# The second graph layer's edge attention in one gathering pass, with a running maximum over groups of 16 tiles

### Which function is being tuned?

```python
def _L1_gnn_ref(h, adj, direction, W_forward, W_reverse, attn_forward):
    h_fwd = h @ W_forward.T
    h_rev = h @ W_reverse.T
    src, dst = (adj[0], adj[1])
    messages = h_fwd[src] * direction[:, 0:1] + h_rev[src] * direction[:, 1:2]
    scores = jnp.einsum('ef,hf->eh', messages, attn_forward[0])
    scores = jax.nn.leaky_relu(scores, negative_slope=0.2)
    exp_scores = jnp.exp(scores - scores.max(axis=0, keepdims=True))
    sum_exp = jax.ops.segment_sum(exp_scores, dst, num_segments=N)
    norm = exp_scores / (sum_exp[dst] + 1e-10)
    outs = [jax.ops.segment_sum(messages * norm[:, hd:hd + 1], dst, num_segments=N) for hd in range(H)]
    return jnp.stack(outs, axis=1).reshape(N, -1)
```

### What does the change do?

The projection stores one table of 136 words a row, in place of the two. The scores, the softmax and the attention are one stage. Each row is gathered once, into 32 slots (two groups) in place of 16. For each group of 16 tiles VectorE forms scores, leaky ReLU and the maximum of each partition; TensorE transposes the four maxima, VectorE reduces them and updates the largest so far, and TensorE spreads the result to all partitions. ScalarE takes the exponentials against that running maximum. At the start of each group the block of `A` that is being filled, and its denominators, are multiplied by the exponential of the old maximum less the new one; a table `refs` keeps the maximum that each block was last brought to, and the guard of 1e-10 is scaled by it at the end. ScalarE now scales both halves of a message; VectorE adds them for 8 tiles at a time, builds 8 one-hot matrices in one instruction, and weighs two tiles in one instruction. Block numbers are read into registers four at a time.

```diff
-def score_edges(nc, S):
...
-def attend_edges(nc, S):
+def attend_edges(nc, S):
...
             def _(pool):
-                gather(pool, S, rec, RW, S.rows128, G, IB, s_rows, s_msg, s_index)
+                pool.sem_inc(s_scored, 2)
+                with pool.Fori(0, STEPS // 2) as i:
+                    for q in range(2):
+                        for h in range(2):
+                            g, at, slot = i * 2 + q, i * (2 * U) + q * U + h * HALF_, q * U + h * HALF_
+                            pool.wait_ge(s_scaled, at + HALF_)
+                            pool.wait_ge(s_scored, g + 1)
+                            pool.tensor_copy(IB[:, slot:slot + HALF_].unsqueeze(2),
+                                             rec[:, bass.ds(at, HALF_), 0:1]).then_inc(s_index, 1)
+                            settle(pool, s_index, g * 2 + h + 1, S, S.scrap)
+                            for b in range(slot, slot + HALF_):
+                                pool.indirect_dma_start(G[:, b, :], None, S.rows136,
+                                                        bass.IndirectOffsetOnAxis(ap=IB[:, b:b + 1], axis=0)).then_inc(s_rows[b], 16)
...
+                def scale(i, q):                                     # ScalarE
+                    g = i * 2 + q
+                    for b in range(U):
+                        t = g * U + b
+                        if b % HALF_ == 0:
+                            act.wait_ge(s_msg, g * 2 + b // HALF_ + 1)
+                        act.wait_ge(s_rows[q * U + b], gathered + i * 16 + 16)
+                        act.activation(msg[:, q * U + b, :], G[:, q * U + b, 0:F1], ACT.Copy, scale=word(S.rec_d, RW, t, 2))
+                        act.activation(other[:, b, :], G[:, q * U + b, F1:2 * F1], ACT.Copy,
+                                       scale=word(S.rec_d, RW, t, 3)).then_inc(s_scaled, 1)
+                def exponentials(i, q):
+                    act.wait_ge(s_neg, i * 2 + q + 1)
+                    act.activation(fac[q], dif[q], ACT.Exp)
+                    for h in range(HEADS1):
+                        last = act.activation(prob[q][:, :, h:h + 1], score[q][:, :, h:h + 1], ACT.Exp, bias=neg[q][:, h:h + 1])
+                    last.then_inc(s_exp, 1)
+                def probabilities(i, q):
+                    g = i * 2 + q
+                    act.wait_ge(s_exp, g + 1)
+                    for h in range(2):
+                        act.wait_ge(s_mm, g * U + h * HALF_ + HALF_)
+                        act.copy(R[:, h * HALF_:(h + 1) * HALF_, D:D + HEADS1],
+                                 prob[q][:, h * HALF_:(h + 1) * HALF_, :]).then_inc(s_prob, 1)
...
+                def scores(i, q):                                    # VectorE
+                    g = i * 2 + q
+                    for b in range(U):
+                        dve.wait_ge(s_rows[q * U + b], gathered + i * 16 + 16)
...
+                    dve.tensor_tensor(fwd, rows[:, :, P:P + HEADS1], spread(d0, shape), ALU.mult)
+                    st.then(dve.tensor_tensor(rev, rows[:, :, P + HEADS1:W1], spread(d1, shape), ALU.mult))
+                    dve.sem_inc(s_scored, 1)
+                    st.then(dve.tensor_tensor(score[q], fwd, rev, ALU.add))
+                    st.then(dve.scalar_tensor_tensor(score[q], score[q], 0.2, score[q], ALU.mult, ALU.max))
+                    st.then(dve.tensor_tensor(score[q], score[q], spread(cols(pen, g * U, U).unsqueeze(2), shape), ALU.add))
+                    dve.tensor_reduce(top[q], score[q].rearrange("p t n -> p n t"), AX.X, ALU.max).then_inc(s_top, 1)
+                def maxima(i, q):
+                    dve.wait_ge(s_turn, i * 2 + q + 1)
+                    st.then(dve.tensor_reduce(some, ps[0:HEADS1, 4, 0:P], AX.X, ALU.max))
+                    st.then(dve.tensor_tensor(largest, largest, some, ALU.max))
+                    dve.tensor_scalar(diag, S.ident[0:HEADS1, 0:HEADS1], largest, None, ALU.mult).then_inc(s_diag, 1)
+                def everywhere(i, q):
+                    dve.wait_ge(s_all, i * 2 + q + 1)
+                    st.then(dve.tensor_scalar(neg[q], ps[:, 5, 0:HEADS1], -1.0, None, ALU.mult))
+                    dve.tensor_tensor(dif[q], neg[q], neg[1 - q], ALU.subtract).then_inc(s_neg, 1)
+                def messages(i, q, h):
...
+                    dve.tensor_tensor(hot[:, h * HALF_:(h + 1) * HALF_, :], spread(S.iota.unsqueeze(1), [P, HALF_, P]),
+                                      spread(rec[:, bass.ds(at, HALF_), 1:2], [P, HALF_, P]), ALU.is_equal)
+                    dve.wait_ge(s_scaled, at + HALF_ + 2 * U)
+                    st.then(dve.tensor_tensor(m, m, other[:, h * HALF_:(h + 1) * HALF_, :], ALU.add))
+                    dve.sem_inc(s_msg, 1)
+                def rescale(i, q):
...
+                    dve.tensor_tensor(rows, rows, spread(fac[q].unsqueeze(2), [P, HEADS1, F1]), ALU.mult)
+                    dve.tensor_tensor(a[:, D:D + HEADS1], a[:, D:D + HEADS1], fac[q], ALU.mult)
+                    st.then(dve.tensor_copy(view3(cols(refs.rearrange("p n h -> p (n h)"), n * HEADS1, NB * HEADS1), HEADS1),
+                                            spread(neg[q].unsqueeze(1), [P, NB, HEADS1])))
+                def weigh(i, q, k):
+                    slot = q * U + 2 * k
+                    shape = [P, 2, HEADS1, F1]
+                    dve.tensor_tensor(R[:, 2 * k:2 * k + 2, 0:D].rearrange("p t (h f) -> p t h f", h=HEADS1),
+                                      spread(msg[:, slot:slot + 2, :].unsqueeze(2), shape),
+                                      spread(prob[q][:, 2 * k:2 * k + 2, :].unsqueeze(3), shape), ALU.mult).then_inc(s_ready, 1)
+                def add(i, q, k):
...
+                    dve.wait_ge(s_mm, pair * 2 + U + 2)
+                    dve.wait_ge(s_acc, pair + 4)
+                    dve.tensor_tensor(a, a, ps[:, k % 4, 0:AW], ALU.add).then_inc(s_acc, 1)
+                def step(i, q, last):
+                    load_nodes(i, q, 0); rescale(i, q)
+                    weigh 0, weigh 1, weigh 2, add 0, weigh 3, add 1
+                    scores(i + q, 1 - q)
+                    messages(i, q, 1)
+                    weigh 4, add 2, weigh 5, add 3
+                    load_nodes(i, q, 1)
+                    maxima(i + q, 1 - q)
+                    weigh 6, add 4, weigh 7, add 5
+                    everywhere(i + q, 1 - q); messages(i + q, 1 - q, 0)
+                    add 6, add 7
...
+                def step(i, q, last):                                # TensorE
+                    pairs(i, q, 0, 4)
+                    turn(i + q, 1 - q)
+                    pairs(i, q, 4, 6)
+                    everywhere(i + q, 1 - q)
+                    pairs(i, q, 6, 8)
...
     project(nc, S, "L1gin", S.A, normalised(S, S.rstd), 0, width, W, copied, 0,
-            stores=[(0, P, S.rows128), (P, width, S.rows8)])
-    score_edges(nc, S)
+            stores=[(0, width, S.rows136)])
     attend_edges(nc, S)
```

More of the change, by code:

```diff
@@ L977, in _ @@
                     finish(dve, t, pr(t), out[:, t % 2, :], step).then_inc(s_fin, 1)
-def score_edges(nc, S):
+def attend_edges(nc, S):
+    W1 = P + 2 * HEADS1
+    HALF_ = U // 2
+    STEPS = NT // U
     take = buffers(S.T)
[L984 to L987, removed]
+    G, IB, pen = take(2 * U, W1), take(1, 2 * U)[:, 0, :].bitcast(I32), take(1, NT)[:, 0, :]
+    fwd, rev = take(U, HEADS1), take(U, HEADS1)
+    score, prob = [take(U, HEADS1) for _ in range(2)], [take(U, HEADS1) for _ in range(2)]
+    top, neg, dif, fac = ([take(1, HEADS1)[:, 0, :] for _ in range(2)] for _ in range(4))
+    refs = take(2 * NB, HEADS1)
+    largest, some, diag = take(1, 1)[0:HEADS1, 0, :], take(1, 1)[0:HEADS1, 0, :], take(1, HEADS1)[0:HEADS1, 0, :]
+    late = take(NB, HEADS1)
+    msg = S.CW[:, 0:2 * U * F1].rearrange("p (b n) -> p b n", b=2 * U)
+    other = S.CW[:, 2 * U * F1:3 * U * F1].rearrange("p (b n) -> p b n", b=U)
+    take = buffers(S.H)
+    hot, R = take(U, P), take(U, AW)
     rec = view3(S.rec_d, RW)
-    with Phase(nc, "l1score") as ph:
+    ps = S.ps
+    with Phase(nc, "l1attend") as ph:
         s_rows, gathered = S.rows_gathered, S.gathered
-        S.gathered += LOOPS * 16
-        s_index = ph.sem("indices_copied")
-        s_done, s_dve = ph.sem("tiles_scored"), ph.sem("vector_step")
+        S.gathered += STEPS // 2 * 16
+        s_index, s_scored, s_scaled, s_msg, s_dve = (ph.sem(n) for n in (
+            "indices_copied", "group_scored", "tiles_scaled", "messages", "vector_step"))
+        s_top, s_turn, s_diag, s_all, s_neg, s_exp = (ph.sem(n) for n in (
+            "partition_maxima", "maxima_transposed", "maxima_spread", "maxima_everywhere", "maxima_negated", "exponentials"))
+        s_prob, s_ready, s_mm, s_acc = (ph.sem(n) for n in (
+            "probabilities_copied", "rows_weighted", "tiles_multiplied", "pairs_added"))
+        s_last, s_fine = ph.sem("last_factors"), ph.sem("last_factors_ready")
         with nc.Block() as block:
@@ L996, in _ @@
```

(192 more changed lines are left out.)

### Where does the old version spend its time?

One profiled execution on the slowest core, in us unless ns is written; L12 is line 12 of the kernel. 1 busy time (PEld: TensorE's weight loads), 2 busy tenths in 40 slices (PEclk: granted clock), 3 DMA queues, 4 the chain that ended last, 5 costly groups with the idle time before them and its releaser, 6 DMA issues. The chain is left out here.

```text
span 13441.1 us, 200236 instructions
## 1 busy us (share of the span) xinstructions
PE 9905.2 (74%) x44077; PEld 6197.7 (46%) x44078; DVE 6362.7 (47%) x16881; ACT 3691.0 (27%) x13921; POOL 5811.7 (43%) x7482
## 2 busy tenths in 40 slices
PE   7970288887810027764949999999988867969966
PEld 6860166655510013333635555555545544624444
DVE  7860177733410037772127777777766660110022
ACT  1110055521200013331215555555544431100011
POOL 4887688730057767771022323232357751010010
PEclk9999699998955556656975555555567768989978
DMA  3210012231000011132320000000023333234422
GB/s 124 77 57 4 13 42 79 93 112 49 10 8 3 3 20 50 50 45 72 110 65 1 1 1 1 1 1 1 1 63 100 100 62 114 101 114 139 133 79 91
DMA packets 713533, 736.58 MB, mean 55 GB/s; under 512 B 145797, under 2 KB 627770, under 8 KB 712146
## 3 DMA queue, kind: packets, MB, share of 16 engines
q1 hardware_dynamic: 556594, 528.65, 12.1%
q0 software_dynamic: 156832, 206.64, 7.2%
HBM read 581.94 MB, written 263.98 MB: 63 GB/s over the span
## 5 line engine op out<-in xcount | busy, mean ns | idle before, releaser
L492 POOL DMA_INDIRECT T<-node_rows,T x3328 | 3197.1, 961 | 969.9 <-issue 904.3
L1124 PE MATMUL ps<-T 128*128 128x264 f32 x1664 | 822.2, 633 | 1425.8 <-DVE T L1096 1420.7
L1124 PEld LDWEIGHTS ps<-T 128*128 128x128 f32 x1664 | 418.8, 287 | 1828.6 <-DVE T L1096 1828.4
L150 POOL DMA_INDIRECT edges_by_destination<-stage x782 | 1121.8, 1434 | 222.5 <-issue 221.3
L1235 DVE TENSOR_REDUCE T<-ps 128x8 f32<-128x1024 f32 x832 | 1018.9, 1225 | 402.3 <-PE ps L1307 402.3
L488 POOL CAST T<-rec_d 128x8 int32 x416 | 88.9, 214 | 2396.6 <-DVE T L1217 1665.9
L1307 PEld LDWEIGHTS ps<-T 8*128 8x128 bf16 x6656 | 635.9, 135 | 696.6 <-issue 696.6
L939 PE MATMUL ps<-T,H 128*128 128x512 f32 (+1 forms) x2100 | 816.4, 550 | 141.9 <-DMA T<-dense 141.9
L1290 PE MATMUL ps<-H,T 128*128 x1664 | 902.5, 645 | 0.3 <-issue 0.3
L1304 PE MATMUL ps<-T 128*128 128x512 bf16 x1664 | 880.2, 631 | 0.7 <-ACT T L1348 0.7
L808 POOL TENSOR_SCALAR CW<-iota,tab 128x128 f32<-128x128 f32 x1472 | 872.1, 614 | 4.6
(11 more groups left out here) (415 smaller groups left out, 18374.9 us busy)
## 6 DMA issues: line engine op xcount, KB each, us to landing
dense<-A SPq DMA_DIRECT2D x1472, 128.0 KB
T<-dense SPq DMA_DIRECT2D x600, 256.0 KB, 2.8
CW<-in_L_w SPq DMA_DIRECT2D x108, 1024.0 KB, 8.1
T<-node_rows,T POOLq DMA_INDIRECT x3328, 2.5
A<-key_rows SPq DMA_DIRECT2D x56, 896.0 KB
T<-tokens SPq DMA_DIRECT2D x54, 512.0 KB, 4.3
outputs<-A SPq DMA_DIRECT2D x54, 512.0 KB, 2.9
edges_by_destination<-stage POOLq DMA_INDIRECT x782, 2.1
```

Of the source, the lines that this page charges most:

```text
L150: pool.indirect_dma_start(table, bass.IndirectOffsetOnAxis(ap=slots[:, b:b + 1], axis=0), stage[:, b * width:(b + 1) * width], None).then_ ...
L492: pool.indirect_dma_start(G[:, b, :], None, table, bass.IndirectOffsetOnAxis(ap=IB[:, b:b + 1], axis=0)).then_inc(s_rows[b], 16)
L1124: pe.matmul(S.ps[:, b // 2 % 4, 0:AW], hot[:, b % 8, :], R[:, b % 8, :], start=(b % 2 == 0), stop=(b % 2 == 1)).then_inc(s_mm, 1)
```

### How long did it take before?

| what | us |
|---|---|
| median of 3 runs | 13439.64 |
| lowest and highest | 13438.77, 13439.71 |
| the profiled execution, its own time | 13442.93 |
| span of its one core | 13441.1 |
| busy: TensorE, VectorE, GpSimd, ScalarE | 9905.2, 6362.7, 5811.7, 3691.0 |

### What was expected?

GpSimd's gather issue was taken as the bound: 21.8 x 52 = 1134 us, plus 45 for the ends, gives 1179 against 2245 before. That saves 1066, for 12374 us, 8 in 10 between 12310 and 12500.

### What happened to the run time?

The edit saved 7.7% of the run time.

The changed kernel took 12406.59 us (median of 4 runs, 12396.93 to 12407.95) against 13439.67 us before. The ratio is 0.9229, with a 95% interval from 0.9213 to 0.9245: 1033 us less.

The account below looks back on a forecast made before the run.

Parts of the forecast that it names:

- The bound: In the merged stage, GpSimd's issue of gathers sets the pace, 21.0 to 21.5 us per 16 tiles, hardly depending on row width.
- GpSimd's floor: In the merged stage, one gather pass of 52 groups at 21 us, as in the stages before: 1092 us.
- The surcharge for VectorE and TensorE: In the merged stage, about 0.8 us a group added because both come close to GpSimd's 21 us, in fixed order.
- TensorE's 20 us: TensorE's time a group in the merged stage: 2 x 2 matmuls at 0.63 us, up to 2.5 us a pair.
- The ends: Filling and draining the merged stage's pipeline, from last rows landed through maximum, exponentials and 16 tiles: about 45 us.
- The way to slower: In the merged stage, the running maximum stops gathering and computing overlapping: 21 + 22.5 us a group, 13502 us; slower: 0.015.

### Why was the prediction right, and where a term was off?

The main cause of the 1033 us is that GpSimd issues 832 gathers fewer. With a useless second gather of 8 words put behind each gather of the new kernel, and the table of 8 words stored again for it, one run took 13429.79 us: 1023 more than without it, and within 8 us of the kernel before (13437.55 in the same series). What else the change did, from the running maximum to the merged instructions, left it no more than these 8 us faster. The running maximum is what makes one pass over the rows enough. The merging was not needed to keep VectorE below GpSimd's pace: with the one-hots and the weighing done tile by tile the kernel took 12348.63 us, 58 less than with both merged.

**The bound, right.** The prediction said that gathering sets the pace before and after, and that a row's width hardly matters. In the new stage the gathers waited 0.6 us for other engines while VectorE waited 254 us for rows. With rows of 128 in place of 136 words the kernel took 12397.43 us, 9 less, and the runs of the two kernels overlap (12393.26 to 12405.86 and 12396.93 to 12407.95). The time, 12406.59 us, is 33 over the predicted 12374 and inside the range of 12310 to 12500.

**GpSimd's floor, too low.** The step "GpSimd's floor is that of the stages before, 52 x 21 = 1092 us" was mis-sized: the gathering took 1171 us, 22.5 for each of the 52 groups of 16 tiles. The gathers kept their number and became 1046 ns long, in place of 948 in the stage that gathered 8 words and 971 in the one that gathered 128. The 21 us a group were close to the first of these stages (1090 us); 98 ns times 832 are 82 us, and the gathering exceeded the floor by 79. This is not a wait, so no view of waits shows it; it lies in the length of GpSimd's own instruction, and only the timeline beside VectorE's explains it.

The change had given VectorE longer operations with two tensors in SBUF: one-hots of 128x1024 at 1.23 us, where before they were 128x128 at 0.29 us with one tensor, and weighing of 128x512 at 0.69 in place of 128x256 at 0.42. In the trace of the new kernel the 85 gathers that began inside such a one-hot took 1439 ns in the mean, the 202 inside the weighing 1102, the 127 inside the addition to the accumulator, which reads one tensor from SBUF and one from PSUM, 945, and the 286 that began while VectorE was idle 952. The first two groups hold 74 of the 85 us by which all gathers together exceed 944 ns each. With the one-hots built by single-operand instructions the mean gather fell to 1022 ns and the kernel took 12373.04 us; with the weighing cut to single tiles as well, 992 ns and 12348.63 us. The same short one-hots with two tensor operands gave 1054 ns and 12405.03 us. That run and the one with a single operand differ by 26 us of gathering, but only 6 of them lie in gathers that began inside the one-hots; the rest comes from where in VectorE's other instructions the gathers began.

The Trainium skill, "SBUF — State Buffer", section "Who interferes with whom", states that a VectorE instruction with two SBUF inputs contends with a GpSimd instruction that reads SBUF, and that the pair of ports which the two engines share is an exclusive lock. The trace agrees with it: 1439 and 1102 ns beside instructions with two tensors in SBUF, 945 beside one with a tensor in PSUM. The same section reports that a probe saw no DMA held up by such an instruction, and infers that building the descriptors takes the write side of the pair alone; for these gathers, whose row numbers lie in SBUF, the measurement says otherwise. No run here shows the port itself.

**The surcharge for VectorE and TensorE, wrong.** The prediction put VectorE at 18 to 19 us a group plus stalls, TensorE at 20, said that they "come close and follow each other in a fixed order", and added 0.8 us a group. With half of the gathers left out (one run, 12158.59 us) the other engines ran at their own pace, 18.1 us a group, stalls between them included, where the changed kernel took 22.7. They had 4.6 us of room, and the surcharge should have been nothing. TensorE's 20 us came from 633 ns for each matmul, but matmuls overlap: already in the stage before, 1664 of them kept TensorE busy for 822 us, 15.8 a group. In the new stage one took 522 ns, with the granted clock at 0.75 in place of 0.61, and they filled 590 us, 11.3 a group. VectorE was busy for 14.8 us a group. The 0.8 us stood in for the longer gathers by luck: 52 x 0.8 = 42 us against the 79 us by which the gathering exceeded its floor of 1092.

**The ends, slightly too dear.** Filling and draining was put at 45 us; after the last gather 37 were left. The sum was 1134 + 45 = 1179 us against 1171 + 37 = 1208.

**The way to slower**, 13502 us, needed the gathering of a group and the work on it to alternate, 43.5 us a group. With slots for two groups the gather of one group ran under the work on another, at 22.5.

### What carries over to other kernels?

Where one engine issues all gathers at a fixed price each, count the gathers: fetching 8 more words with a row is nearly free (at most 9 us here), while a second gather for each of the 832 tiles cost 1.23 us a tile. Once such an engine is the bound, the form of its neighbour's instructions counts even when the neighbour has room. Here eight one-hots in one instruction with two tensors in SBUF took VectorE 1.23 us in place of 2.4 for eight instructions with one tensor, and the kernel was 34 us slower for it, through GpSimd's instructions that it held up. Eight short instructions with two tensors won nothing (12405.03 us), so look at the operands as well as at the length. When a producer shows no waits and is slower all the same, compare the minimum, median and mean length of its instruction (940, 947 and 1046 ns here), and sort the long ones by what the other engines were doing when they began.

### What did the runs show of the hardware that was not expected?

- An indirect DMA issued by GpSimd gets longer when it begins inside an operation of VectorE with two tensors in SBUF: single ones of 1.82 us in place of 0.94. In the 85 cases inside a merged one-hot it was longer by what was left of that operation less about 0.1 us. Beside an operation with one tensor in SBUF and one in PSUM it was not (945 ns in the mean of 127). GpSimd's one-word operation behind the copy of indices took 205 ns in the run with short two-operand one-hots and 298 with the long ones.
- TensorE's granted clock was 0.50, the level of 1.2 GHz, in the first stage before, where TensorE did nothing. It averaged 0.61 in the third stage before and 0.75 in the new stage, both between the levels of 1.2 and 2.4 GHz, and a matmul took 522 ns in place of 633. The higher clock came with less work: TensorE was busy 822 of 1120 us in the third stage before and 627 of 1208 in the new one. Its waits for weighed rows were 407 of at most 1.8 us before, and 100 of at most 4.9 us in the new stage, where it also waited 52 times for the maxima, 280 us in all. Why more was granted no run shows.
